# Embedding bags of 32 features: two features moved from counting to gathering, and a gather queue with three semaphores instead of two

## The edit

Twenty features are counted and twelve gathered, so there are 48 tiles instead of 40, and every feature from 3 on has three adds; the last (tile 47) is in feature 18, stage 5, as before. A buffer has three semaphores, and gather l waits until gather l - 3 has landed. The head of each tile loads one more register, each add one more. A tile has at least three gathers, where it had at least two.

```diff
-M = 22
+M = 20
...
-def turn(l):
-    return l % 2
+TURNS = 3
...
-ADDS = (0, 5, 10), (3, 10)
+ADDS = (0, 5, 10), (2, 7, 12)
 FIRST_ADD = 2, 8
...
-        rows_in = [[sem(f"rows_in{k}_{x}") for x in range(2)] for k in range(BUFFERS)]
+        rows_in = [[sem(f"rows_in{k}_{x}") for x in range(TURNS)] for k in range(BUFFERS)]
...
-                n = pool.value_load(depth[0:1, bass.ds(b + column(k), 1)], min_val=2, max_val=L)
+                n = pool.value_load(depth[0:1, bass.ds(b + column(k), 1)], min_val=TURNS, max_val=L)
                 landed = [pool.value_load(arrived[0:1, x, bass.ds(b + column(k), 1)], min_val=0, max_val=16 * L * BODIES)
-                          for x in range(2)]
+                          for x in range(TURNS)]
                 with ExitStack() as deeper:
                     for l in range(L):
-                        if l > 1:
+                        if l >= TURNS:
                             deeper.enter_context(pool.If(n > l))
-                        x = turn(l)
-                        if l > 1:
-                            pool.wait_ge(rows_in[k][x], landed[x] + 16 * sum(turn(i) == x for i in range(l)))
+                        x = l % TURNS
+                        if l >= TURNS:
+                            pool.wait_ge(rows_in[k][x], landed[x] + 16 * sum(i % TURNS == x for i in range(l)))
                             pool.sem_inc(fill_begun, 1)
...
-                step(nc.vector.tensor_reduce(out=runs_f, in_=fits.rearrange("p t (q x) -> p t q x", x=4)[:, :, :, 1::2],
-                                             axis=AX_X, op=ALU.add))
-                step(nc.vector.tensor_reduce(out=turn_f[:, 1, :], in_=runs_f, axis=AX_X, op=ALU.add))
-                step(nc.vector.tensor_scalar(depth_f, depth_f, 2.0, None, ALU.max))
-                step(nc.vector.tensor_scalar(turn_f[:, 1, :], turn_f[:, 1, :], 1.0, None, ALU.max))
+                for x in range(TURNS):
+                    step(nc.vector.tensor_reduce(out=turn_f[:, x, :], in_=fits[:, :, x::TURNS], axis=AX_X, op=ALU.add))
+                step(nc.vector.tensor_scalar(depth_f, depth_f, float(TURNS), None, ALU.max))
+                step(nc.vector.tensor_scalar(turn_f, turn_f, 1.0, None, ALU.max))
                 step(nc.vector.tensor_copy(depth[:], depth_f))
-                step(nc.vector.tensor_tensor(turn_f[:, 0, :], depth_f, turn_f[:, 1, :], ALU.subtract))
...
                 rows_then = [dve.value_load(arrival[0:1, x, column(t):column(t) + 1], min_val=16, max_val=16 * L * BODIES)
-                             for x in range(2)]
-                for x in range(2):
+                             for x in range(TURNS)]
+                for x in range(TURNS):
                     dve.wait_ge(rows_in[k][x], rows_then[x])
```

More of the change, by code:

```diff
@@ L108, in build_embedding_bag @@
     assert STAGES % AHEAD == 0 and P_COLUMNS % 2 == 0 and L < 32 and LAST_BAGS == 4 and 2 * EVICTIONS % SETS == 0
-    assert L % 4 == 0 and TRIO * L <= 64 and WIDE <= 512 and HALF == 2 * P and 2 * PARTS * E <= 512
+    assert TRIO * L <= 64 and WIDE <= 512 and HALF == 2 * P and 2 * PARTS * E <= 512
     assert (M - 1) * V + J * P <= F * V and F * V + SKIP < 1 << 24
@@ L162, in build_embedding_bag @@
         depth = sb("depth", [P, TILES], I32)
-        arrived, arrival = (sb(name, [P, 2, TILES], I32) for name in ("arrived", "arrival"))
+        arrived, arrival = (sb(name, [P, TURNS, TILES], I32) for name in ("arrived", "arrival"))
         is_nan = sb("is_nan", [P, max(BLOCKS, SLOTS) * E], U8)
@@ L199, in build_embedding_bag @@
         rank_f, depth_f = piece(TILES, F32), piece(TILES, F32)
-        runs_f = until[:, 4 * TILES:(4 + L // 4) * TILES].rearrange("p (t q) -> p t q", t=TILES)
-        turn_f, arrival_f = (until[:, 2 * x * TILES:2 * (x + 1) * TILES].rearrange("p (x t) -> p x t", x=2) for x in range(2))
+        turn_f, arrival_f = (until[:, TURNS * x * TILES:TURNS * (x + 1) * TILES].rearrange("p (x t) -> p x t", x=TURNS)
+                             for x in range(2))
         halves = piece(P + L + 1).bitcast(F16)
@@ L655, in find_depths @@
                 step(nc.vector.tensor_reduce(out=depth_f, in_=fits, axis=AX_X, op=ALU.add))
-                step(nc.vector.tensor_reduce(out=runs_f, in_=fits.rearrange("p t (q x) -> p t q x", x=4)[:, :, :, 1::2],
-                                             axis=AX_X, op=ALU.add))
-                step(nc.vector.tensor_reduce(out=turn_f[:, 1, :], in_=runs_f, axis=AX_X, op=ALU.add))
-                step(nc.vector.tensor_scalar(depth_f, depth_f, 2.0, None, ALU.max))
-                step(nc.vector.tensor_scalar(turn_f[:, 1, :], turn_f[:, 1, :], 1.0, None, ALU.max))
+                for x in range(TURNS):
+                    step(nc.vector.tensor_reduce(out=turn_f[:, x, :], in_=fits[:, :, x::TURNS], axis=AX_X, op=ALU.add))
+                step(nc.vector.tensor_scalar(depth_f, depth_f, float(TURNS), None, ALU.max))
+                step(nc.vector.tensor_scalar(turn_f, turn_f, 1.0, None, ALU.max))
                 step(nc.vector.tensor_copy(depth[:], depth_f))
-                step(nc.vector.tensor_tensor(turn_f[:, 0, :], depth_f, turn_f[:, 1, :], ALU.subtract))
                 for k in range(BUFFERS):
                     mine = slice(column(k), column(k) + BODIES)
-                    for x in range(2):
+                    for x in range(TURNS):
                         nc.vector.tensor_tensor_scan(arrival_f[:, x, mine], turn_f[:, x, mine], turn_f[:, x, mine], 0.0,
                                                      ALU.add, ALU.max).then_inc(scanned, 1)
-                dve.wait_ge(scanned, 2 * BUFFERS)
+                dve.wait_ge(scanned, TURNS * BUFFERS)
                 step(nc.vector.tensor_tensor(turn_f, arrival_f, turn_f, ALU.subtract))
```

## What the kernel has to compute

```python
B, F, V, L, E = (512, 32, 12500, 20, 64)
flat = tables.reshape(F * V, E)                      # float32
offs = jnp.arange(F, dtype=ids.dtype)[None, :, None] * V
emb = flat[ids + offs]                               # ids (B, F, L), uniform in 0..V-1
mask = (jnp.arange(L) < lengths[..., None])          # lengths (B, F), uniform in 0..20
pooled = jnp.einsum('bfle,bfl->bfe', emb, mask)
return jnp.nan_to_num(pooled.reshape(B, F * E))
```

## Where the time went without the edit

| | |
|---|---|
| time, median of 3 runs | 1194.96 us (1187.88 to 1197.51) |
| profiled execution | 1195.52 us, span 1193.6 us, granted clock 0.994 |
| TensorE matmul busy | 1120.4 us (94%), 11049 matmuls (8624 `sums`, 1892 `pairs`, 528 `rest`) |
| VectorE / ScalarE / GpSimd busy | 981.8 / 927.0 / 534.8 us |
| gathers (L427) | 413, first at 87.0 us, last at 953.0 us; issue to landing 2.4 / 2.6 / 4.1 us (least, median, most) |
| scatters of the sort (L402) | 40, mean 1178 ns, from 17.1 to 75.1 us |
| stores of gathered sums (L437) | 40, mean 1050 ns, from 290.0 to 983.4 us |
| adds of a tile (L800) | 40, mean 2421 ns, from 166.5 to 975.0 us |
| VectorE idle before `onehot_p`, waiting for `pairs` | 131.5 us |

### One profiled run, no edit

One profiled execution on the slowest core, in us unless ns is written; L12 is line 12 of the kernel. 1 busy time (PEld: TensorE's weight loads), 2 busy tenths in 40 slices (PEclk: granted clock), 3 DMA queues, 4 the chain that ended last, 5 costly groups with the idle time before them and its releaser, 6 DMA issues.

```text
span 1193.6 us, 32807 instructions
## 1 busy us (share of the span) xinstructions
PE 1120.4 (94%) x11049; PEld 966.4 (81%) x11049; DVE 981.8 (82%) x3220; ACT 927.0 (78%) x1365; POOL 534.8 (45%) x519
## 2 busy tenths in 40 slices
PE   3599999999999999999999999999998999999996
PEld 1388888888888888888888888888887888888886
DVE  9887888989798897979879888987986798787760
ACT  3579787787978879787887978778795878879780
POOL 4864555556556445565546555455556520000000
PEclk9999999999999999999999999999999999999998
DMA  5423334243442524435243442524233230312210
GB/s 197 162 62 97 82 87 132 84 144 99 119 138 76 146 81 130 127 90 156 58 146 101 136 119 77 167 59 133 70 80 81 67 93 29 108 36 80 64 49 5
DMA packets 63923, 118.44 MB, mean 99 GB/s; under 512 B 30120, under 2 KB 31742, under 8 KB 63840
## 3 DMA queue, kind: packets, MB, share of 16 engines
q1 hardware_dynamic: 46608, 102.19, 27.4%
q0 software_dynamic: 16032, 15.00, 6.4%
q10 hardware_dynamic: 1200, 0.50, 0.2%
HBM read 87.19 MB, written 4.62 MB: 77 GB/s over the span
## 4 chain that ended last, share of the span: by engine, by line
DMA 39%; PE 20%; issue 19%; POOLq 6%; POOL 6%; ACT 2%; DVE 0%; DVEq 0%
DMA rows<-tables,row_now 38%; PE sums L525 14%; POOL rows L427 5%; PE pairs L515 4%; POOLq L417 3%; PE rest L543 2%; POOLq L416 2%; POOL out_gathered L437 1%; ACT table L482 1%; POOLq L422 1%; POOLq L425 0%; ACT counts L470 0%; ACT table L486 0%; POOLq L426 0%; DVE gathered L800 0%
## 5 line engine op out<-in xcount | busy, mean ns | idle before, releaser
L525 PE MATMUL sums<-table,counts 128*128 128x192 bf16 x8624 | 889.4, 248 | 0.0
L525 PEld LDWEIGHTS sums<-table,counts 128*128 128x128 fp8e3 x8624 | 760.9, 96 | 49.8 <-issue 0.2
L470 ACT ACTIVATE counts<-pairs 128x588 int16<-128x588 f32 (+1 forms) x968 | 615.0, 651 | 203.7 <-PE pairs L515 201.4
L427 POOL DMA_INDIRECT rows<-tables,row_now x413 | 439.4, 1064 | 389.8 <-DMA rows<-tables,row_now 247.0
L742 DVE TENSOR_SCALAR onehot_j<-ramp,j_of,worth 128x296 bf16<-128x296 f16 x1848 | 582.4, 356 | 0.0
L515 PE MATMUL pairs<-onehot_j,onehot_p 128*128 128x294 bf16 x1892 | 399.7, 291 | 50.0 <-DVE onehot_j L742 27.0
L740 DVE TENSOR_TENSOR onehot_p<-ramp,p_of 128x256 bf16<-128x256 f16 x924 | 266.8, 289 | 143.2 <-PE pairs L515 131.5
L515 PEld LDWEIGHTS pairs<-onehot_j,onehot_p 128*128 128x128 bf16 x1892 | 176.7, 97 | 128.4 <-DVE onehot_j L742 35.1
L543 PE MATMUL rest<-table,minus_eye 128*128 128x448 bf16 x528 | 150.7, 366 | 5.8 <-ACT rest L478 1.5
L482 ACT ACTIVATE table<-rest 128x896 f32<-128x896 f32 x132 | 121.1, 917 | 18.6 <-PE rest L543 3.4
L486 ACT ACTIVATE table<-rest 128x896 f32<-128x896 f32 x132 | 121.1, 918 | 14.4 <-PE rest L543 0.9
(11 more groups left out here) (68 smaller groups left out, 80.7 us busy)
## 6 DMA issues: line engine op xcount, KB each, us to landing
table<-tables SPq DMA_DIRECT2D x154, 448.0 KB, 3.5
rows<-zeros SPq DMA_DIRECT2D x40, 640.0 KB, 4.2
rows<-tables,row_now POOLq DMA_INDIRECT x413, 2.6
out_counted<-pooled SPq DMA_DIRECT2D x132, 21.0 KB
rows<-lookup_ids SPq DMA_DIRECT2D x1, 903.0 KB, 7.7
rows<-lookup_lengths SPq DMA_DIRECT2D x1, 903.0 KB, 9.5
out_counted<-pooled SPq DMA_DIRECT2D x44, 1.0 KB
sorted_records<-records,rank POOLq DMA_INDIRECT x40
```

Of the source, the lines that this page charges most:

```text
L427: nc.gpsimd.indirect_dma_start(out=rows[:, k, l * E:(l + 1) * E], out_offset=None, in_=table_rows, in_offset=bass.IndirectOffsetOnAxis(ap= ...
L470: nc.scalar.activation(dst, src, ACT.Copy).then_inc(counts_saved, 1)
L525: last = nc.tensor.matmul(sums[h][:, k * PARTS * E:(k + 1) * PARTS * E], counts[h][:, j, :, k], parts[:, :, j, :, 1], start=(j == 0 and k ...
```

## Forecast, written ahead of the run

TensorE was taken to bound the kernel: 1195 us less 103 us for two features gives 1092 us, plus 3 us for longer preparation and 9 us for lateness makes 1104 us; range 1088 to 1132 us, 8 times in 10.

## On the chip

The edit saved 8.2% of the run time.

The changed kernel takes 1098.63 us (median of 10 runs, 1087.71 to 1104.27) against 1193.94 us for the kernel before beside it (1187.88 to 1198.26). The ratio is 0.918, 95% interval 0.914 to 0.922. The forecast was 1104 us, from 1088 to 1132.

A forecast was written before the change was run, and what follows sets the result against it.

The forecast's parts named there:

- TensorE has two features less to count: Counting on TensorE: 502 matmuls a feature at 976 in 100 us, 51.4 us each; two fewer take 103 us off.
- most of the 247 us of landing waits: GpSimd's waits for gathers to land: most of 247 us goes, as three gathers with gaps take 3.9 us.
- the slow end that the prediction named: GpSimd's gathers: landings stretch, pace stays 2.1 us, 500 take 1050 us, kernel 1270 us; slower by over 1%: chance 0.02.
- The gather phase: GpSimd's gathering with 500 gathers: 886 us in all, from 99 us to about 985 us.
- gaps 136: GpSimd's idle gaps between gathers: 452 of 0.3 us, 136 us.
- heads of tiles 139: Start of each tile on GpSimd: 48 at 2.9 us (2.1 plus 0.8 for the register), 139 us.
- landings 25: GpSimd's remaining waits for gathers to land: 25 us of the gather phase.
- The 9 us for lateness: End of gathering, some 8 us after the schedule: one-hots come late and TensorE loses those 8 us; 9 in the sum.
- VectorE's half add more per feature: Adds on VectorE: half of one more per feature, at 2.42 us, against 12.9 us idle in 100; counted as nothing.
- 3 for the preparation: Longer preparation ahead of the steady part: 2 to 3 us more, 3 in the sum.

## Afterwards

### Why the prediction was right

**The main cause of the gain: TensorE has two features less to count.** The prediction took 502 matmuls a feature, 976 in 100 us, 51.4 us a feature, 103 us for two. The traces show 1004 matmuls less and 102.7 us less of matmul time. With only the counting taken away (two features neither counted nor gathered, everything else as before) the kernel took 1092.2 us beside 1197.7 us, a ratio of 0.914 against 0.918 for the full change. So the gain comes from there, and the rest of the change only has to avoid giving it back.

**What lets it through: the third gather under way.** The prediction said that most of the 247 us of landing waits would go, since three gathers with their gaps fill the 4.2 us in which two had repeated. Measured: 102.5 us of waits left (40 us beyond the gaps of 0.3 us that they hold, where it had been 195), three gathers in 4.3 us, 1.59 us a gather over the whole phase instead of 2.00. With two under way and all else changed, the kernel took 1251.9 us, 4.8% more than before, at 1.96 us a gather. That is the slow end that the prediction named (pace unchanged, 1270 us), and the third semaphore keeps the kernel from it. By itself, with 22 features still counted, it brought 0.6% (1189.0 beside 1197.7 us).

The Trainium skill, on the page "DMA: Bandwidth & Descriptors", section "Anatomy of one DMA — SWDGE (gpsimd) path", says that a DMA issued by GpSimd has a fixed cost of about 2 us, mostly the wait until the data is confirmed to have landed, and a cost for its bytes at 436 GB/s. By that, as an estimate, the 32 KB of a gather add 0.08 us. The traces agree in kind, at somewhat more: issue to landing is 2.6 us (median) with two under way and 2.7 us with three, and the waits fall by overlapping that time, not by shortening it.

**The gather phase was put too long.** The prediction had 886 us, from 99 to 985 us. The gathers ran from 99.4 to 949.1 us, 850 us. Their number and busy time were right (500 and 532 us against 501 and 531.4). The idle time ahead of them was not: 300 us forecast (gaps 136, heads of tiles 139, landings 25), 268.9 us measured, of which 5 us lie ahead of the first gather. The 102.5 us of landing waits are 207 waits that hold a gap of 0.3 us each, so 40 us are waits beyond the gaps, against 25 forecast. The 166.4 us of "issue" are 294 pieces; 246 of them at 0.3 us are gaps, 74 us, and some 92 us are left for 48 heads, 1.9 us each. The forecast had 2.9 us each: the 2.1 us of before and 0.8 us for one more register load. So the gaps were right, and the mis-sized term is the heads, 47 us too high; the load that was added does not show.

**The 9 us for lateness came true in size by luck: the mechanism was another.** The prediction let the last gather end 8 us behind the schedule of the last add, and charged 9. In fact the last gather of the changed kernel started at 948.1 us, 24 us ahead of the last add at 971.9 us, so on the predicted path nothing would have been lost. What is late is a store. `add_rows` may overwrite the sums of a group of four tiles only once GpSimd has stored them, and GpSimd issues these stores behind the gathers of the tile that waits for them and of the next one. In the profiled execution of 1088.7 us the stores came just in time (the add of tile 40 waited 1.6 us). In a longer one (1094.5 us) they came 3.4 us later, VectorE waited 5.5 us, and TensorE lost 60 matmuls, 6.1 us; by estimate somewhat under half of that is the granted clock, 0.50 and then 0.84 in the 10 us behind the wait, and the rest the wait itself. The executions from 1098 us on were not profiled. With the stores issued one tile earlier, and nothing else changed, all executions took 1085.7 to 1087.4 us, beside 1086.9 to 1101.3 us for the changed kernel: a median of 9.3 us less. Four gathers under way did the same by another road (1087.7 to 1090.2 us).

**One loss was counted twice.** The prediction started from 1195 us and added 9 us for lateness. But the 1195 us already held such a loss: in the profile before, VectorE was idle for 9.1 us ahead of the add at 917.7 us, and the fourth of the stores that this add waits for had started at 914.22 us, 3.5 us ahead, as in the kernel with two gathers under way:

```profile
914.22 0.96 POOL L437 DMA_INDIRECT out_gathered<-gathered,place_now  x1 [0.30 <-issue]
...
917.71 2.29 DVE L800 TENSOR_REDUCE gathered<-rows 128x64 f32<-128x1280 f32 x1 [9.08 <-issue]
```

With the third gather alone the kernel with 22 features settled at 1189 us. So the sum should have been 1189 - 103 + 3 for the preparation = 1089 us without lateness, where the kernels with early stores or four gathers are (1086.9 and 1089.5 us). With the 9 us of the forecast on top it is 1098 us, and the measured medians are 1098.6 and 1096.1 us. So the forecast of 1104 us was high by this double count, 6 us.

**VectorE's half add more per feature** was counted as nothing. Its wait for `pairs` fell from 131.5 to 84.1 us and TensorE's pace did not change (975 matmuls in 100 us), so that holds in this kernel.

### What to carry to other kernels

When a DMA is issued and then waited for, count how many are under way before asking how fast each is: the pace within a tile was the repeat time over the number in flight (4.2 us by two, 4.3 us by three). With four it was the issue time itself, 1.3 us: no more than about 2 us of waiting was left beyond the gaps. When work is moved from one engine to another, price the mover's pace over the whole phase, and take the loss that the median of before already holds out of the base before adding a new one. An in-order queue can be early with its main work and late with a small job that stands behind it: look at what ends a wait, not only at the last instruction of each group.

### What was not expected of the hardware

Between executions of the same kernel the stores' start differed by 3.4 us after some 750 us of gathering, and that was enough to move the time, since the slack was about nothing. Behind a wait of 5.5 us of VectorE, in which TensorE was idle for 4.8 us, the granted clock was 0.50 to 865 us and 0.84 to 870 us (0.83 in the mean of 20 us); behind one of 9.1 us, in the profile before, it was 0.84 over 20 us.
